# One program without barriers: the first block of the shared expert beside the last routing

## The diff under test

All stages become one program: every engine runs its part of attention, experts and shared expert one after the other, and only semaphores order them. Tensors get fixed addresses in zones, so that the next stage's buffers lie where nothing live is. Four things move:

- Weight preparation and batch 0's preparation are one sequence. The key/value weights load in four parts; the query weights are quantised behind batch 0's context, and the output weights are turned after step 0.
- The steps after the loop are replaced by one written order for each engine (`FINAL`). It holds what is left of batches 29 to 31 and all of block 0 of the shared expert (`HeadBlock`: G, U, D are gate, up, down of a column tile; W the splits of streamed weights; H the product and its split; Y the gated sum), and the splits and gathers of experts 0 and 1. Block 0's gated result goes back to `base_rows`.
- The shared weights' first ranges and block 1's x load and split beside the last expert. From then on x for block n+1 is split at column tile 5 of block n into a second buffer.
- The weighted sum of picked expert rows goes from GpSimd (a multiply and an add) to VectorE (one operation), spread over column tiles; block 0 and block 1 are both summed within block 1. GpSimd only issues the gathers.

```diff
+    # FINAL (name@batch; without a batch: HeadBlock and the experts)
+        "tensor": ("S0@31 o@30 xnT@29 S1@31 T0@31 logits@29 T1@31 T2@31 S2@31 T3@31 T4@31 S3@31 T5@31 G0 T6@31 U0 "
+                   "PV0@31 G1 T7@31 PV1@31 U1 T8@31 G2 T9@31 U2 T10@31 oqT@30 D0 T11@31 wp@30 G3 PV2@31 U3 PV3@31 G4 "
+                   "o@31 D1 pos@29 U4 oqT@31 D2 wp@31 G5 xnT@30 U5 logits@30 G6 D3 pos@30 U6 xnT@31 D4 logits@31 G7 D5 "
+                   "pos@31 U7 D6 G8 D7 U8 G9 D8 U9 G10 D9 U10 prep0 D10").split(),
+        "vector": ("o_sums@30 M0@31 M1@31 o@30 o_top@30 M2@31 M3@31 o_scale@30 o_inv@30 Wd0 logits@29 M4@31 M5@31 Wg0 "
+                   "X0 X1 X2 X3 M6@31 Wu0 M7@31 Wg1 o_sums@31 Wu1 H0 r_sum@29 r_probs@29 r_top@29 r_id@29 r_expert@29 "
...
+                   "p_valid@31 p_row@31 p_drop1@31 p_drop2@31 p_drop3@31 p_int@31 H7 p_next@31 Wd4 Wg5 Wu5 H8 Wd5 H9 "
+                   "H10 R0 R1 Y0 Y1 Y2 Y3").split(),
+        "gpsimd": ("x_res@30 o@30 o_int@30 x1_mv@30 base@30 rms@30 x_res@31 o@31 o_int@31 scatter@29 x1_mv@31 base@31 "
+                   "rms@31 scatter@30 scatter@31 gather0 gather1").split(),
...
+    # HeadBlock.tensor, a D stage
+            pe.wait_ge(self.h_ready, j + 1)
+            pe.wait_ge(self.w_lo, self.lo_order.index(f"Wd{j // 2}") + 1)
+            for i in range(TT):
+                last = three(self.nc, self.c.banks[i], [t[:, i * P:(i + 1) * P] for t in self.hT[j % 2]],
+                             [t["d", j // 2][:, j % 2, :] for t in (self.hi, self.lo)], j == 0, j == JS - 1)
+            last.then_inc(self.c.head_down, 1)
...
+    # Experts.tensor
+        pe.wait_ge(self.c.head_out, TT)
+        self.run(pe, step)
...
+    # tensor, setup
+        for name in ("ctx0", "ctx1", "ctx2", "ctx3"):
+            stage(name, 0, 0)
+        pe.wait_ge(wkv_lo, 2 * DC)
+        for name in ("v1", "v0", "k3", "k2", "k0", "xqT", "v2"):
+            stage(name, 0, 0)
+        weights_turned(0, 0)
+        weights_turned(0, 1)
+        pe.wait_ge(wT_done, 2)
+        for name in ("q", "k1", "qT"):
+            stage(name, 0, 0)
...
-                            pool.tensor_scalar(picked[:, i % 2, j, :], picked[:, i % 2, j, :], weights[:, i, j:j + 1], None,
-                                               ALU.mult).then_inc(sum_step, 1)
-                            settled(pool, sum_step, done + (2 * j + 1))
-                            last = pool.tensor_tensor(total[:, i, :], total[:, i, :], picked[:, i % 2, j, :], ALU.add)
+    # SharedExpert.vector
+        def combine(n, k, i):
+
+            of_slot = n * (TT // 2) + i // 2
+            dve.wait_ge(self.base_loaded, n * 16 + 16)
+            dve.wait_ge(self.picked_in[i % 2], of_slot * (16 * TOPK) + 16 * TOPK)
+            if i == 0:
+                wait(dve, self.sum_step, n * (TT * (TOPK - 1)))
+            for j in range(TOPK):
+                if j:
+                    dve.wait_ge(self.sum_step, n * (TT * (TOPK - 1)) + (i * (TOPK - 1) + j))
+                last = dve.scalar_tensor_tensor(out=self.total[:, i, :], in0=self.picked[:, i % 2, j, :],
+                                                scalar=self.weights[k][:, i, j:j + 1], in1=self.total[:, i, :],
+                                                op0=ALU.mult, op1=ALU.add)
+                last.then_inc(self.sum_step if j + 1 < TOPK else self.picked_out[i % 2], 1)
...
+            for j in range(JS):
+                if n is FIRST:
+                    self.dve_split_weights(dve, self.pieces_before(j))
...
+                if n is FIRST and j < TT:
+                    combine(0, 1, j)
+                elif n is FIRST and j - (TT + 2) in range(TT):
+                    combine(1, 0, j - (TT + 2))
+                elif n is not FIRST and j in COMBINE_AT:
+                    combine(n, k, COMBINE_AT.index(j))
+                if j == SPLIT_AT and n is not LAST:
+                    self.dve_split_x(dve, n + 1, 1 - k)
```

More of the change, by code:

```diff
@@ L33 @@
 FJ = [(0, 128), (128, 128), (256, 96)]
+FK = len(FJ)
+S2 = CAP // P
 FS = 1408
@@ L36 @@
 TB = 512
+TT = TB // P
 NB = T // TB
@@ L58, in settled, with three @@
     wait(eng, sem, n)
+def three(nc, out, left, right, first=True, last=True):
+    for n, (i, j) in enumerate(PASSES):
+        done = nc.tensor.matmul(out, left[i], right[j], start=first and n == 0, stop=last and n == 2)
+    return done
 class Dram:
@@ L74, in __init__, with __call__, skip @@
         self.wscale = dram("weight_scales", (2, D))
[L77 to L80, removed]
+class Zone:
+    def __init__(self, nc, at, end):
+        self.nc, self.at, self.end = nc, at, end
+    def __call__(self, name, shape, dt=F32):
+        size = 2 if dt == BF16 else 4
+        for n in shape[1:]:
+            size *= n
+        at, self.at = self.at, self.at + (size + 31) // 32 * 32
+        assert self.at <= self.end, (name, self.at, self.end)
+        return self.nc.alloc_sbuf_tensor_at(name, shape, dt, offset=at)
+    def skip(self, size):
+        self.at += size
+        return self
@@ new lines, with __init__ @@
+BASE, SHARED_RAW, EXPERT, RING_SLOT = 16512, 3 * DC * FS * 4, 64544, 6 * 2 * P * DC * 4
+MAP_A = (BASE, BASE + SHARED_RAW)
+MAP_K = [(MAP_A[1] + k * EXPERT, MAP_A[1] + (k + 1) * EXPERT) for k in range(2)]
+MAP_TOP = (MAP_K[1][1], 229344)
+class Common:
+    def __init__(self, nc, stack):
+        top = Zone(nc, *MAP_TOP)
+        self.ident = top("ident", [P, P])
+        self.gate_w = top("gate_w", [P, TT, TOPK + 1])
+        self.after_common = top.at
+        self.s_ps = stack.enter_context(nc.psum_tensor("s_ps", [P, HG, 512], F32))
+        self.prep_ps = [stack.enter_context(nc.psum_tensor(f"prep_ps{i}", [P, 512], F32)) for i in range(2)]
+        self.pt_ps = stack.enter_context(nc.psum_tensor("pt_ps", [P, 512], F32))
+        self.tail_ps = stack.enter_context(nc.psum_tensor("tail_ps", [P, 512], F32))
+        self.banks = [self.s_ps[:, i, :] for i in range(HG)] + [t[:, :] for t in (*self.prep_ps, self.pt_ps, self.tail_ps)]
@@ L94, in attention @@
[L94 to L104, removed]
@@ L273, in attention @@
-        kT = [[sb(f"kT{k}{i}", [P, NG, MP], F32R) for i in range(2)] for k in range(2)]
-        v = [sb(f"v{k}", [KP, KM, D]) for k in range(2)]
-        neg_max = sb("neg_max", [N, H])
-        probs = sb("probs", [N, 2, HG, MP])
-        sums = [sb(f"sums{k}", [N, H]) for k in range(2)]
-        rsums = sb("rsums", [N, H])
-        pT = [sb(f"pT{i}", [KP, KM, HG * N]) for i in range(2)]
-        oT = [sb(f"oT{k}", [P, NG, N]) for k in range(2)]
-        o, oq = sb("o", [N, D]), sb("oq", [N, D], BF16)
@@ new lines, in __init__, with sem, sync, tensor @@
+        self.y_stored = sem("y_stored")
+class HeadBlock:
+    PAIRS = (JS + 1) // 2
+    BANKS = [(4, 5)] * 3 + [(6, 4), (5, 6), (4, 5)] * 2 + [(6, 4), (5, 6)]
+    def __init__(self, nc, c, dr, stack, sw_gate, sw_up, sw_down, order):
+        self.nc, self.c, self.dr, self.sources = nc, c, dr, (sw_gate, sw_up, sw_down)
+        self.hi_order = [n for n in order["scalar"] if n[0] == "W"]
+        self.lo_order = [n for n in order["vector"] if n[0] == "W"]
+        def sem(name):
+            return stack.enter_context(nc.semaphore(name))
+        zone = Zone(nc, *MAP_A)
+        self.x_in = zone("qx_in", [P, DC, TB])
+        self.xT = [zone("qxT0", [P, DC, TB], F32R), Zone(nc, *MAP_A)("qxT1", [P, DC, TB], F32R)]
+        self.act_g = zone("qact_g", [P, TB])
+        self.raw, self.hi, self.lo = {}, {}, {}
+        start = zone.at
+        for p in range(self.PAIRS):
+            js = min(2, JS - 2 * p)
+            z = Zone(nc, start, MAP_A[1]).skip(p % 2 * RING_SLOT)
+            for w, shape in (("g", [P, DC, js * P]), ("u", [P, DC, js * P]), ("d", [P, js, D])):
+                again = Zone(nc, z.at, MAP_A[1])
+                self.raw[w, p], self.lo[w, p] = z(f"q{w}{p}_in", shape), again(f"q{w}{p}1", shape, F32R)
+                self.hi[w, p] = z(f"q{w}{p}0", shape, F32R)
+        self.total = z("qtotal", [P, TT, D])
+        top = Zone(nc, c.after_common, MAP_TOP[1])
+        self.hT = [[top(f"qhT{k}{i}", [P, TB], F32R) for i in range(2)] for k in range(2)]
+        self.x_loaded, self.gu_loaded, self.d_loaded = sem("qx_loaded"), [sem("qgu0"), sem("qgu1")], [sem("qd0"), sem("qd1")]
+        self.gate_loaded, self.base_loaded = sem("qgate_loaded"), sem("qbase_loaded")
+        self.x_hi, self.x_lo, self.w_hi, self.w_lo = sem("qx_hi"), sem("qx_lo"), sem("qw_hi"), sem("qw_lo")
+        self.g_full, self.u_full, self.act_done = sem("qg_full"), sem("qu_full"), sem("qact_done")
+        self.h_step, self.h_ready = sem("qh_step"), sem("qh_ready")
+    def sync(self, sp, name):
+        gate, up, down = self.sources
+        p = int(name[-1]) if name[-1].isdigit() else 0
+        j0, j1 = 2 * p, min(2 * p + 2, JS)
+        if name == "hx":
+            settled(sp, self.c.xnT_stored, 16 * 5)
+            sp.dma_start(self.x_in[:, :, :], self.dr.xnT.rearrange("(c p) t -> p c t", p=P)[:, :, 0:TB]).then_inc(self.x_loaded, 16)
```

(134 more changed lines are left out.)

2261 lines of the change are left out of this document (1213 added, 1048 removed), and 18 rows, old and new, of tables (FINAL, ORDER).

## The computation

```python
# x (32,112,512), ctx (32,375,512); attention, 16 heads of 32, int8-like rounding (qdq) of x, wq, o, wp
q = qdq(layernorm(x)) @ qdq(wq).T + bq
k, v = split(ctx @ wkv.T + bkv)
o = softmax(q k^T / sqrt(32)) v
x = x + qdq(o) @ qdq(wp).T + bp
# feed-forward on inp = layernorm(x), T = 3584 tokens
xn = w_norm * inp * rsqrt(mean(inp**2) + 1e-6)
w, sel = top_k(softmax(xn @ w_router), 4)          # 32 experts, F = 352
out[t] = sum over the 4 experts e of t, if t is among e's first 256 tokens:
         w * ((silu(xn @ w_gate[e]) * (xn @ w_up[e])) @ w_down[e])
sh = (silu(xn @ sw_gate) * (xn @ sw_up)) @ sw_down  # FS = 1408
x = x + inp + out + sigmoid(xn @ w_shared_gate) * sh
```

## Baseline

| | |
|---|---|
| time, median of 3 runs | 2364.22 us (2362.58 to 2364.9) |
| the profiled execution, its span | 2360.87 us, 2359.2 us |
| PE busy | 2212.5 us (94%), 16404 matmuls |
| DVE, ACT, POOL busy | 1288.8, 1142.4, 1044.2 us |
| mean granted TensorE clock | 0.967 |
| HBM read, written | 183.93, 46.36 MB |

### One profiled run, no edit

How to read it: one execution, slowest core, us unless ns; L and a number is a source line. 1 busy time by engine, 2 the same in 40 slices (tenths; PEclk the granted TensorE clock), 3 DMA queues, 4 the chain that set the end, 5 groups by cost and what they waited for, 6 DMA issues and landing times. The chain is left out here.

```text
span 2359.2 us, 48978 instructions
## 1 busy us (share of the span) xinstructions
PE 2212.5 (94%) x16404; PEld 1879.6 (80%) x16404; DVE 1288.8 (55%) x2759; ACT 1142.4 (48%) x2692; POOL 1044.2 (44%) x1062
## 2 busy tenths in 40 slices
PE   3999999999999999999945999999799999999999
PEld 2788888888888888888735999999787877877877
DVE  3456656656656656656634676766553233233333
ACT  2576666666666666666623666666331011011010
POOL 0134444444444444444432222222086855855856
PEclk6999999999999999999957999999999999999999
DMA  3111111111111111111115776767723132131221
GB/s 117 39 59 48 55 61 48 54 61 48 54 61 48 53 61 49 53 61 49 36 32 194 243 246 228 248 232 238 282 92 104 36 107 87 56 107 62 80 73 52
DMA packets 154200, 230.86 MB, mean 98 GB/s; under 512 B 52432, under 2 KB 85200, under 8 KB 154160
## 3 DMA queue, kind: packets, MB, share of 16 engines
q1 hardware_dynamic: 135984, 184.13, 23.5%
q0 software_dynamic: 18176, 46.21, 6.6%
HBM read 183.93 MB, written 46.36 MB: 98 GB/s over the span
## 5 line engine op out<-in xcount | busy, mean ns | idle before, releaser
L1313 ACT ACTIVATE sact_g<-g_ps 128x512 f32<-128x512 f32 x77 | 46.2, 599 | 565.7 <-PE u_ps L1261 565.7
L759 PE MATMUL prep_ps<-wkvT,ctxT 128*125 128x512 f32 x1152 | 293.0, 403 | 4.3 <-DVE ctxT L517 3.9
L759 PE MATMUL prep_ps<-ctxT,wkvT 128*128 128x376 f32 x1536 | 294.3, 340 | 0.0
L562 DVE TENSOR_REDUCE neg_max<-s_ps 112x2 f32<-112x750 f32 x256 | 238.0, 931 | 97.5 <-PE s_ps L813 97.5
L731 ACT ACTIVATE pT<-pt_ps 125x448 f32<-125x448 f32 x384 | 210.4, 548 | 165.3 <-PE pt_ps L822 140.4
L724 ACT ACTIVATE probs<-s_ps,neg_max 112x375 f32<-112x375 f32 x512 | 289.3, 582 | 0.8 <-DVE neg_max L562 0.8
L1338 DVE TENSOR_TENSOR sprod<-sact_g,u_ps 128x512 f32<-128x512 f32 x77 | 52.9, 687 | 400.9 <-ACT sact_g L1313 400.9
L759 PEld LDWEIGHTS prep_ps<-ctxT,wkvT 128*128 128x128 f32 x1536 | 258.0, 188 | 0.4 <-ACT v L708 0.3
L822 PEld LDWEIGHTS pt_ps<-ident,probs 112*125 112x125 f32 x1536 | 217.0, 191 | 49.1 <-issue 13.5
L822 PE MATMUL pt_ps<-ident,probs 112*125 112x112 f32 x1536 | 241.8, 281 | 11.0 <-ACT probs L724 5.6
L759 PEld LDWEIGHTS prep_ps<-wkvT,ctxT 128*125 128x125 f32 x1152 | 207.9, 187 | 53.7 <-DVE ctxT L517 4.6
(11 more groups left out here) (181 smaller groups left out, 3993.6 us busy)
## 6 DMA issues: line engine op xcount, KB each, us to landing
ctx_in<-in_ctx_dram SPq DMA_DIRECT2D x32, 750.0 KB
gate_in<-in_L_ffn_w_gate_dram SPq DMA_DIRECT2D x32, 704.0 KB, 4.7
up_in<-in_L_ffn_w_up_dram SPq DMA_DIRECT2D x32, 704.0 KB, 6.0
down_in<-in_L_ffn_w_down_dram SPq DMA_DIRECT2D x32, 512.0 KB, 7.0
expert_rows<-y SPq DMA_DIRECT2D x32, 512.0 KB, 2.7
x_in<-in_x_dram SPq DMA_DIRECT2D x32, 224.0 KB, 2.6
x_res<-in_x_dram SPq DMA_DIRECT2D x32, 224.0 KB, 2.6
base_rows<-base SPq DMA_DIRECT2D x32, 224.0 KB
```

Source lines behind the costliest of these rows:

```text
L562: dve.tensor_reduce(neg_max[:, 2 * p:2 * p + 2], s_ps[0:N, two, 0:M], axis=AX.X, op=ALU.max, negate=True).then_inc(max_ready, 1)
L759: done = nc.tensor.matmul(out, left[i], right[j], start=first and n == 0, stop=last and n == 2)
```

## A guess before measuring

TensorE was taken to set the time in steady loops, the change acting elsewhere: 63 us (block 0 in the hole) + 20 (setup) + 12 (change to shared expert) + 9 (x splits) = 104, so 2260 us, range 2236 to 2290.

## On the chip

Run time went down by 1.7%.

The changed kernel takes 2323.07 us (median; 2321.44 to 2325.95) where the kernel before takes 2363.91 us: a ratio of 0.9829, 95% interval 0.9812 to 0.9846. It is faster by some 41 us, and not by the 104 us that were forecast. The profiled execution has a span of 2321.1 us.

A forecast was written before the change was run, and what follows sets the result against it.

The forecast's parts named there:

- the setup: First 60 us, 36 of them idle on TensorE; weight loads and splits still pace some of it; 20 us gained.
- the hole: TensorE's little-work stretch from 1165 to about 1266 us: last batch's tail, last routing, slot load and row gather; 101 us.
- the merged stretch: Block 0 of the shared expert put beside last routing and gather: 101 + 89 us becomes 127, 63 us gained.
- Its slower kernel of 2372 us: VectorE's fixed order lets chains hold each other up, picked rows again in block 1, eating all 104 us; chance 0.03 slower.
- splitting x a block ahead: In the shared expert, it removes the other six waits of the 22.8 us for x: 9.1 us gained.
- The change from experts to shared expert: 11.6 of 45 us idle, clock averaging 0.81; weights and x split beside the last expert gain 12 us.
- The wait for picked rows: At the change from experts to shared expert VectorE now also waits for picked rows, so only 12 us were counted.
- The sums on VectorE: In the shared expert, 16 a block at about 0.75 us, 12 us of a block's 89, should stay hidden.

## Review

### Why the prediction was wrong on the size

**The direction was right, and the setup in part.** The forecast was that most of block 0 of the shared expert would fit into the hole that the last routing and the gather leave on TensorE (101 us with little work), that preparing the weights beside batch 0 is worth 20 us, and that 104 us go in all, to 2260 us with a range of 2236 to 2290. The kernel takes 2323.07 us and gains 41 us. The wait of 23.6 us for gathered rows went. The first scores start at 56.1 us instead of 74.4, but the first output projection only at 119.0 us instead of 131.5, as the output weights are now turned in between and the clock is low for 10 us there. So setup gave 12.5 of its 20 us.

**The step that failed most was the size of the merged stretch.** The forecast took hole and block, 101 + 89 us, down to 127 us: 112 us of dense work and 15 us of waiting, 26 us more than the hole alone. Measured from the output projection of batch 29, the third from the last, to the first expert product, the path grew from 109.5 to 172.0 us, by 62.5 us. The work itself was near the forecast (396 matmuls of block 0 at 0.227 us are 90 us); TensorE was idle for 33.8 us where 15 were allowed, and 29 us of its busy time there ran at the lower clock, for which the forecast had no term.

The main cause is that a written order for each engine joins two chains, and whatever stands ahead in it holds up the other chain. Three places carry it, two in this stretch and one in the shared expert, each shown by moving entries of the order and nothing else. Beside the edits the changed kernel took 2316.4 us. With the split of block 0's first down weights moved behind the copies of batch 31's probabilities it took 2303.5 us: ScalarE had sat 13.6 us for that load, TensorE 12.1 us for ScalarE. With two of block 0's products moved ahead of routing steps on VectorE it took 2307.0 us: TensorE's next column tiles had waited 5.5 and 3.5 us for a bank that the products free. With the sums of the picked rows moved one column tile later in block 1 it took 2306.0 us: there VectorE had waited for the gathers with the next product behind them, and TensorE 9.5 us. That is 32.7 us together, of the 56 by which 2316.4 us misses the forecast; read in the stages that each edit touches it is 27 to 32 us. All three, with addresses divisible by 128 as well, gave 2277.7 us. The forecast had named this mechanism as the way to a slower kernel, and allowed 15 us for the whole stretch. (Its slower kernel of 2372 us would take 112 us of losses; the 104 us that it names give 2364.)

**The waits cost their length or some 2 us more, and the low clock is a loss of its own.** With the 12.1 us wait gone, 10 to 14 us went; with waits of 9.4 us for the products cut to 1.4 and one of 1.8 us new, 8 to 9 us; with the 9.9 us in block 1 cut to 2.3, 10 us. The granted clock was 0.50, the lower of the two levels (1.2 GHz), from 1157 to 1191 us. It fell 5.6 us before the 12.1 us wait, in an idle stretch of 1.9 us among small matmuls, and it fell at 1156 us without that wait too; the wait only kept it low for 34 us instead of 17. Four transposes take 1.15 us behind the wait, 1.18 us before it and 0.59 us at the full clock. "TensorE: Matmul & The Clock Gate" of the Trainium skill, in "What's actually happening", has it that the array is throttled by default and that activity releases it; the trace agrees, with 0.59 us again at 1191.98, behind twelve matmuls of 512 columns without a gap.

**A term was missing altogether: the price of a matmul changed.** The forecast took every matmul to cost what it had cost. In the shared expert 12 matmuls of 512 columns went from 2.72 to 2.79 us and in the experts 12 of 256 columns from 1.36 to 1.40 us: the new zones give other addresses to their operands. That addresses alone do it is shown by kernels in which nothing else moved. With addresses divisible by 128 a block of the shared expert took 89.8 us instead of 91.8; with addresses divisible by 64 the experts' stage took 429.1 us instead of 439.0. So splitting x a block ahead did remove its waits, 9.1 us as forecast, and the blocks of 91.8 us before are blocks of 91.8 us after, because the slower matmuls took back 2 us in each of six. Addresses are worth about 20 us in the two stages together, an estimate from the 10 us of each, as no kernel tried had both. Here the same page of the Trainium skill, in "Step-by-step: what each phase is for", says that the moving operand and the weight load have read ports of their own and that loading the next weights takes no read bandwidth from the running matmul. Whether the two reads meet is not shown here; what is shown is that the same matmuls cost up to 5% more or less by the place of their operands, and the measurement decides. "SBUF — State Buffer", in "SBUF: two separate sides", says that TensorE waits for no other engine's access; that agrees with the kernel with addresses divisible by 128, in which the other engines' work was as before and 12 matmuls took 2.72 us instead of 2.79.

**The change from experts to shared expert gave about what was forecast, and the addresses hid it.** From the first expert product to the first shared one the kernel lost 6.8 us where 12 were forecast. With addresses divisible by 64, where the experts' matmuls cost 1.36 us for 12 as before, this stretch is 16.7 us shorter than before. The 13.7 us wait for x is gone. The wait for picked rows that the forecast named as its risk there came one tile later, as the 9.5 us in block 1.

**The sums on VectorE stayed hidden** from block 2 of the shared expert on, as forecast: steady blocks show TensorE busy without a gap.

Still open: the last 16 us of the merged stretch, which with all edits is 42 us longer than before where 26 were forecast (TensorE is idle for 19 us in it, in waits of up to 3.1 us, and the clock is low for some 20 us), the spread of some 5 us in setup between profiles of kernels that don't differ there, and the rule by which addresses set the price of a matmul.

### What to carry to other kernels

When two chains are merged into one fixed order for each engine, list for every entry what it waits for, loads above all, and what stands behind it: a load's wait put ahead of another chain's copy cost 10 to 14 us here, and one move in a string gave it back. Size a merged stretch by its waits and by the clock in it, not by the sum of its work. When a rewrite gives tensors new addresses, compare the start-to-start time of a steady row of matmuls before and after, since the waits don't show that each of them became dearer, and the busy time mixes it with the clock.

### What the runs showed of the hardware

The time of a steady matmul depends on where its operands lie in SBUF. 128x128 by 512 columns, per matmul: 226.7 ns (2.72 us for 12) with weights, x and h at addresses divisible by 128 (worked out from the kernels' allocations); 232 to 233 ns with the high weights and h at 32 modulo 64, or at 64 modulo 128. 128x128 by 256 columns: 113 ns with weights at 0 and rows at 64 modulo 128 or the other way round, in two kernels; 117 ns with one of them at 32 modulo 64; 119 ns with both at 0 modulo 128 in two kernels; and 117 ns again in a third kernel with weights at 0 and rows at 64, so the offset modulo 128 alone does not settle it. The same instructions at the same granted clock of 1.00 were compared each time.
